# Four PSUM banks for the turned context, and work moved between ScalarE, VectorE and GpSimd in a decoder layer

## Chip, cores and metric

The kernel runs on all 8 cores of one Trainium2 chip. The metric is the time of one execution in device microseconds, that of the slowest core. Each core computes 64 of the 512 query rows by itself; no core sends anything to another.

## What is computed

One decoder layer on x (2 x 256 x 512) with a context (2 x 512 x 512): causal self-attention of 32 heads of 16, cross-attention of one head of 512 with RMS-normed context, queries and keys, and a feed-forward block whose activations are rounded to 8-bit codes; a layer norm without weights follows each. Cut to what matters:

```python
q, k, v = (heads(x @ W.T + b) for W, b in ((Wq, bq), (Wk, bk), (Wv, bv)))
att = softmax(where(causal, q @ k.T / 4, -inf))
x = layernorm(x + merge(att @ v) @ Wo.T + bo)

fn = rmsnorm(ctx, fn_w)
Q, K = rmsnorm(x @ xWq.T + xbq, qn_w), rmsnorm(fn @ xWk.T + xbk, kn_w)
x = layernorm(x + softmax(Q @ K.T / sqrt(512)) @ fn)

qg, sg = codes(bf16(x) * inv_gate)
qu, su = codes(bf16(x) * inv_up)
inter = bf16(clip(silu(qg @ w_gate.T * sg * s_wgate) * (qu @ w_up.T * su * s_wup), -10, 10))
qi, si = codes(inter * inv_inter)
x = layernorm(x + qi @ w_down.T * si * s_wdown)
```

`codes` divides each row by its largest magnitude / 127 and rounds.

## The kernel before

The program has one stream of instructions per engine, written out by hand in `decoder_core`; semaphores (`done`, `loaded`) order the engines among each other, and each engine runs its own stream strictly in order. Rows of 64 queries with 512 features are held folded, as 128 partitions x 256.

SyncE issues all loads in one queue, in the order of lines 180 to 196: two parts of `first` (x and half of Wk; ScalarE issues the other two), `small` (columns of features, selectors, and from column `MASK` on the 384 columns of the causal masks), `rest`, `wq`, `wv`, `ctx_rows`, `xwk`, `rows`, `wo`, `xwq`, then what the feed-forward block needs.

The stages, with the names that the steps below use:

- Self-attention. TensorE makes keys (`keys`, L213), queries (L355) and values (`values`, L248, and `values_from_parts`, L242, from parts rounded to fp32r). VectorE spreads the queries over the heads (`spread_queries`, L629) and masks the scores of 8 groups of 4 heads (`mask_scores`, L638); ScalarE takes the exponents (`exps`, L503). The two halves of v are copied from PSUM by VectorE (L713) and ScalarE (L567). The probabilities are transposed on TensorE (`turn_probs`, L264), copied to SBUF by VectorE or ScalarE (`turn`, L646 and L511), and multiplied with v (`mix`, L277). `rden` (L726) holds the reciprocal denominators; `spread_rden` (L255) and `own_rden` (L734) bring them into the layout of the result, and `select_heads` (L662) applies them.
- Context. ScalarE sums the squares of `ctx_rows` (L521), GpSimd scales the rows (`fn`, L859), TensorE transposes them (`turn_context`, L281), four blocks of 512 columns through two PSUM banks in turn. ScalarE rounds each block to fp32r (`context_high`, L518), and VectorE takes the remainder (`context_low`, L650). The cross weights xwk are split the same way: the high part on ScalarE (`cross_weights_high`, L514), the low part on GpSimd (L863).
- Cross keys. `cross_keys` (L311) multiplies both parts in 48 products, spread between the steps of the self-attention. Squares of the keys (`key_squares`, L531), their sum over features (`square_sum`, L683, and `key_norms`, L328), and the weighted keys (`weigh_keys`, L673) follow. `weigh_context` (L657) multiplies the context in place by its norm weights, for the attended rows later.
- Output projection, first layer norm (`statistics`, `cross_stats`, L341), cross queries (L407), their transposes (L414), cross scores (L419), their scale `kappa` (L593), softmax (L775 on), attended rows (L439), second layer norm.
- Feed-forward block. The rows are scaled, their largest magnitude `am` found (L792), rounded (L799 to L802), transposed (L452), clipped into `quant_t` (L805); gate and up products (L460) follow, then the gate's arithmetic on VectorE (L811 to L818) and ScalarE (L607 to L610), codes again (L825, L826), the down product (L475) and the last layer norm. `x3` (L809) is the normalised input for the last sum. GpSimd multiplies the gate and up weights `gu` (L870) by their scales as soon as x2 is there, and the down weights (L874) right behind.

`keep_busy` (L204) issues products of zeros into an unused bank while TensorE would otherwise wait; their number at each place stands in line 40.

## Time and profile before

| | us |
|---|---|
| three timed runs | 87.11, 88.41, 89.57 |
| their median | 88.41 |
| the profiled execution | 87.65 |
| its slowest span (core 3) | 85.9 |
| its fastest span (core 0) | 83.9 |

The span runs from a core's first to its last instruction; the time of the execution holds some 1.75 us more around the slowest of them. In the rows below, PE is TensorE's product and PEld its weight load, DVE is VectorE, ACT is ScalarE, POOL is GpSimd, SPq SyncE's queue of issues. The clock is the granted one as a share of 2.4 GHz: 1.00 or 0.50, or a mean of both over a stretch. A timeline row merges instructions of one kind: start, duration from the first start to the last end, engine, line, operation, tile written <- tiles read, shape, count, and in brackets the idle time of the engine just before and who ended it.

### The profile page before, as it was taken

To read this page: it belongs to the slowest core of one execution; us is meant where nothing else is said; L and a number is where in the kernel's file an instruction comes from. 1 tells how busy PE (TensorE), PEld (TensorE's weight loads), DVE (VectorE), ACT (ScalarE), POOL (GpSimd) and SP (SyncE) were. 2 spreads that over 40 slices of the span, in tenths; PEclk is the share of its full clock that TensorE was granted. 3 is DMA by queue.
4 is the path that set the end of the run, shared out by engine and by line. 5 is a ranking of instruction groups with operands and counts; after the bars stand their busy time and mean duration, and the time that the engine had idled before them with its cause. 6 is when DMAs were issued, how large, how long until landed. Compare 5 with 4: busy or idle time off the path is not lost.

```text
span 85.9 us, 1243 instructions; the slowest of 8 cores (83.9 to 85.9 us)
## 1 busy us (share of the span) xinstructions
PE 70.7 (82%) x437; PEld 47.5 (55%) x437; DVE 42.4 (49%) x134; ACT 32.9 (38%) x95; POOL 25.7 (30%) x35
## 2 busy tenths in 40 slices
PE   0099899799988577999989999979699985997930
PEld 0078686343665354676766686626365963974520
DVE  0023000535955909999974726990314378257330
ACT  2322322277999999723203033035340202211020
POOL 6600000099926940950000008999000000000000
PEclk9999999999999999999999999999999999579999
DMA  0999999899999998999400000000000000000001
GB/s 15 321 192 273 338 332 340 282 347 367 320 363 359 297 132 274 252 115 251 69 8 0 0 0 0 0 0 0 0 0 8 0 0 0 0 0 0 0 0 61
DMA packets 2885, 11.41 MB, mean 133 GB/s; under 512 B 320, under 2 KB 704, under 8 KB 1984
## 3 DMA queue, kind: packets, MB, share of 16 engines
q1 hardware_dynamic: 2592, 10.82, 43.1%
q10 hardware_dynamic: 288, 0.52, 2.6%
q8 instruction: 3, 0.05, 0.3%
q14 instruction: 2, 0.02, 0.0%
HBM read 11.21 MB, written 0.13 MB: 132 GB/s over the span
## 4 chain that ended last, share of the span: by engine, by line
PE 30%; DVE 23%; DMA 19%; ACT 18%; issue 4%; SPq 3%; DVEq 0%; ACTq 0%
DMA ctx_rows_sb<-ctx_rows 19%; ACT probs_sb L503 8%; PE bank L311 7%; PE bank L319 5%; PE bank L206 5%; PE bank L460 4%; SPq L178 3%; DVE fn_hl_sb L650 3%; ACT junk_sb L521 3%; DVE fn_sb L657 3%; PE bank L439 2%; DVE wv_sb L683 2%; DVE probs_t_sb L646 2%; PE bank L341 2%; DVE first_sb L673 2%
## 5 line engine op out<-in xcount | busy, mean ns | idle before, releaser
L311 PE MATMUL bank<-fn_hl_sb,xwk_hl_sb 128*128 128x512 f32 x48 | 13.0, 409 | 0.0
L870 POOL TENSOR_TENSOR gu_sb<-gu_sb,s_gu_rows_sb 128x512 f32<-128x512 f32 x4 | 5.9, 1504 | 14.2 <-DVE x_sb L677 14.2
L311 PEld LDWEIGHTS bank<-fn_hl_sb,xwk_hl_sb 128*128 128x128 f32 x48 | 8.5, 188 | 2.7 <-issue 0.8
L210 PE MATMUL bank<-first_sb 128*128 128x256 f32 x16 | 5.4, 511 | 4.5 <-DMA first_sb<-first 4.5
L856 POOL TENSOR_TENSOR fn_hl_sb<-wv_sb,fn_hl_sb 128x512 fp32r<-128x512 f32 x4 | 5.0, 1277 | 13.6 <-ACT fn_hl_sb L494 13.6
L206 PE MATMUL bank<-zeros_sb 128*128 128x256 bf16 x66 | 8.6, 275 | 0.0
L206 PEld LDWEIGHTS bank<-zeros_sb 128*128 128x128 bf16 x66 | 6.4, 104 | 1.8 <-issue 1.1
L210 PEld LDWEIGHTS bank<-first_sb 128*128 128x128 f32 x16 | 4.2, 270 | 5.3 <-DMA first_sb<-first 4.5
L503 ACT ACTIVATE probs_sb<-probs_sb,neg_max_sb 128x128 f32<-128x128 f32 (+1 forms) x16 | 7.0, 442 | 0.0
L638 DVE CUSTOM_DVE_ANT_0 probs_sb<-bank,small_sb 128x128 f32<-128x128 f32 (+1 forms) x16 | 4.8, 354 | 3.6 <-PE bank L231 3.6
L863 POOL TENSOR_TENSOR xwk_hl_sb<-xwk_sb,xwk_hl_sb 128x512 fp32r<-128x512 f32 x4 | 5.0, 1272 | 3.5 <-ACT xwk_hl_sb L494 3.5
L531 ACT ACTIVATE wv_sb<-bank,small_sb 128x512 f32<-128x512 f32 x4 | 2.7, 686 | 7.2 <-PE bank L311 7.2
L490 ACT ACTIVATE st_sb<-st_sb 128x1 f32<-128x1 f32 x3 | 0.9, 294 | 11.4 <-DVE st_sb L691 11.4
L859 POOL TENSOR_TENSOR fn_sb<-ctx_rows_sb,ctx_rms_sb 128x512 f32<-128x512 f32 x4 | 4.1, 1050 | 2.2 <-ACT ctx_rms_sb L491 2.2
L707 DVE COPY q_rows_sb<-bank 128x128 f32<-128x128 f32 x2 | 0.5, 286 | 7.7 <-PE bank L319 7.7
L231 PE MATMUL bank<-k_t_sb,q_heads_sb 64*128 64x128 f32 (+1 forms) x32 | 3.7, 348 | 0.5 <-issue 0.5
L248 PE MATMUL bank<-wv_sb,first_sb 128*128 128x512 f32 x8 | 4.0, 618 | 0.0
L702 DVE TENSOR_TENSOR x_hl_sb<-first_sb,x_hl_sb 128x128 fp32r<-128x128 f32 x4 | 1.0, 288 | 5.9 <-ACT x_hl_sb L494 5.9
L210 PE MATMUL bank<-first_sb,rest_sb 128*128 128x256 f32 x16 | 3.7, 386 | 0.2 <-DMA rest_sb<-rest 0.2
L673 DVE TENSOR_SCALAR first_sb<-bank,small_sb,qkw_sb 128x512 f32<-128x512 f32 x4 | 3.2, 804 | 1.2 <-ACT wv_sb L531 1.2
L460 PE MATMUL bank<-gu_sb,quant_t_sb 128*64 128x128 f32 x32 | 3.5, 409 | 0.4 <-DVE quant_t_sb L805 0.4
L277 PE MATMUL bank<-probs_t_sb,v_sb 128*64 128x256 f32 (+1 forms) x32 | 3.5, 337 | 0.4 <-DVE probs_t_sb L646 0.3
(154 smaller groups left out, 128.0 us busy)
## 6 DMA issues: line engine op xcount, KB each, us to landing
wq_sb<-wq SPq DMA_DIRECT2D x1, 1024.0 KB, 10.6
wv_sb<-wv SPq DMA_DIRECT2D x1, 1024.0 KB, 13.4
ctx_rows_sb<-ctx_rows SPq DMA_DIRECT2D x1, 1024.0 KB, 15.9
xwk_sb<-xwk SPq DMA_DIRECT2D x1, 1024.0 KB, 19.0
wo_sb<-wo SPq DMA_DIRECT2D x1, 1024.0 KB, 21.9
xwq_sb<-xwq SPq DMA_DIRECT2D x1, 1024.0 KB, 24.7
gu_sb<-w_gate_up SPq DMA_DIRECT2D x1, 1024.0 KB, 29.1
rows_sb<-rows SPq DMA_DIRECT2D x1, 704.0 KB, 20.4
```

Source lines behind the costliest of these rows:

```text
L206: pe.matmul(dst[:, 0:2 * P], zeros[:].to_broadcast([P, P]), zeros[:].to_broadcast([P, 2 * P]), start=True, stop=True)
L210: return pe.matmul(k_bank[c][:, 0:L], w_keys(k, c), x_t(k), start=(k == 0), stop=(k == KC - 1))
L311: ins = pe.matmul(x_bank[f % 2][:], xwk_hl[:, s, k, block(f)], fn_hl[:, m, k], start=(i == 0), stop=(i == len(steps) - 1))
L319: ins = pe.matmul(dst[side(g), 0:F2], stationary, moving[:, half(g)], start=first_one, stop=last_one)
L460: ins = pe.matmul(dst[side(g), 0:I2], quant_t[:, w, b, h], gu[:, 2 * h + b, w * I + g * I2:w * I + (g + 1) * I2], start=(b, h) == (0, 0), ...
L503: ins = act.activation(probs[:, n, place], probs[:, n, place], ACT.Exp, scale=-1.0, bias=neg_max[:, n, kt:kt + 1], accum_out=den[:, n, kt: ...
L638: ins = dve.tensor_tensor_reduce(probs[:, n, place], s_bank[n % 4][:, place], small[:, m], scale=-1.0, scalar=LOWEST, op0=ALU.add, op1=ALU ...
L673: dve.tensor_scalar(kw[:, f], x_bank[f % 2][:], column(XBK + f), qkw[:, f:f + 1], ALU.add, ALU.mult)\
L856: pool.tensor_tensor(wv_hl[:, 1, k], wv[:, k], f32(wv_hl[:, 0, k]), ALU.subtract).then_inc(done["wv_lo"], 1)
L859: pool.tensor_tensor(fn[:, s, :, 0:F2], ctx_rows[:, s].rearrange("p (g f) -> p g f", g=2), ctx_rms[:, s:s + 1].unsqueeze(2).to_broadcast([ ...
L863: pool.tensor_tensor(xwk_hl[:, 1, k], xwk[:, k], f32(xwk_hl[:, 0, k]), ALU.subtract).then_inc(done["xwk_lo"], 1)
L870: pool.tensor_tensor(gu[:, k], gu[:, k], s_gu_rows[:], ALU.mult).then_inc(done["gu_scaled"], 1)
```

## The change

- The turned context gets four banks (`ctx_bank`) instead of two, so its four blocks are transposed in one go, behind the first two `turn_probs`, and no block waits for `context_low`. The bank of `spread_rden` becomes bank 1, which is also the bank of block 0, so `spread_rden` waits for the first `context_low`.
- Both halves of v are copied by VectorE (`copy_values`). VectorE also rounds blocks 2 and 3 of xwk, ahead of `rden`; GpSimd takes their low parts behind it, and its second low part waits for `rden`.
- VectorE spreads three of the four query groups ahead of the first mask; TensorE puts the queries ahead of the last key product.
- The masks leave `small` and are loaded behind `wv`; they are a load of 128 rows x 1536 bytes, and `small` shrinks from 520 to 136 columns.
- `weigh_context(3)` moves from behind `weigh_keys(2)` to ahead of x1. The transposes of the cross queries move ahead of `key_norms(0)`.
- GpSimd scales `gu` once the cross scores are summed, and `down` once both `quant_t` are there.
- More products of zeros: 25 instead of 22 ahead of the quantiser's statistics, 10 instead of 6 behind them, 2 new ones behind the transposes, 8 instead of 4 ahead of the second codes. (The first two numbers stand as NORM_BUSY and QUANT_BUSY.)

```diff
...
-SOFTMAX_BUSY, NORM_BUSY, QUANT_BUSY, INNER_BUSY = 8, 22, 6, 14
+SOFTMAX_BUSY, NORM_BUSY, QUANT_BUSY, TURN_BUSY, INNER_BUSY, CODES_BUSY = 8, 25, 10, 2, 14, 8
...
-MASK = DELTA + HALF
-SMALL = MASK + 3 * P
+SMALL = DELTA + HALF
...
-        t_bank, x_bank, mix_bank, spread_bank = bank[4:6], [bank[7], bank[6]], bank[2:4], bank[0]
+        t_bank, x_bank, mix_bank, spread_bank = bank[4:6], [bank[7], bank[6]], bank[2:4], bank[1]
+
+        ctx_bank = [bank[1], bank[0], bank[7], bank[6]]
...
+            load("masks", masks[:], a["masks"])
...
                 if d == 0:
                     pe.wait_ge(done["fn"], ST)
-                    pe.wait_ge(done["v_dve"], 1)
-                if d == 1:
-                    pe.wait_ge(done["v_act"], 1)
+                    pe.wait_ge(done["masked"], QUADS - 2)
                 if d >= 2:
-                    pe.wait_ge(done["fn_lo"], d - 1)
+                    pe.wait_ge(done["v_copied"], d - 1)
                 for s in range(ST):
-                    ins = pe.transpose(x_bank[d % 2][:, block(s)], fn[:, s, d // 2, block(d % 2)], ident[:])
+                    ins = pe.transpose(ctx_bank[d][:, block(s)], fn[:, s, d // 2, block(d % 2)], ident[:])
...
-                        pe.wait_ge(done["xwk_hi"], KC)
+                        pe.wait_ge(done["xwk_hi"], 2)
+                        pe.wait_ge(done["xwk_hi_dve"], 2)
...
-            keys(3)
+
+            for k in range(KC - 1):
+                key_product(3, k)
             pe.wait_ge(loaded["wq"], 16)
             for k in range(KC):
                 ins = by_half(q_bank, x_own(k), wq[:, k], k == 0, k == KC - 1)
             ins.then_inc(done["q_summed"], 1)
+            key_product(3, KC - 1).then_inc(done["k_summed"], 1)
...
-            turn_context(0)
-            turn_context(1)
+            for d in range(KC):
+                turn_context(d)
             mix(0)
             turn_probs(2)
             turn_probs(3)
+            pe.wait_ge(done["fn_lo"], 1)
             spread_rden()
-            turn_context(2)
-            turn_context(3)
             mix(1)
...
-            pe.wait_ge(done["ones"], 1)
-            key_norms(0)
             for b in range(BLOCKS):
                 pe.wait_ge(done["xq"], b + 1)
                 pe.transpose(xqt_bank[b][:, 0:P], xq[:, block(b)], ident[:]).then_inc(done["xq_turned"], 1)
+            pe.wait_ge(done["ones"], 1)
+            key_norms(0)
...
+            keep_busy(TURN_BUSY, busy_bank)
...
-            keep_busy(4, busy_bank)
+            keep_busy(CODES_BUSY, busy_bank)
...
-            act.wait_ge(done["v_summed"], 2)
-            copy(v[:, 1], v_bank[1][:]).then_inc(done["v_act"], 1)
             exps(6)
             exps(7)
-            context_high(0)
-            context_high(1)
+            for d in range(KC - 1):
+                context_high(d)
             turn(2)
-            cross_weights_high(2)
-            cross_weights_high(3)
-            context_high(2)
-            context_high(3)
+            context_high(KC - 1)
             turn(4)
...
+            def copy_values(t):
+                dve.wait_ge(done["v_summed"], t + 1)
+                dve.tensor_copy(v[:, t], v_bank[t][:]).then_inc(done["v_copied"], 1)
...
-            spread_queries(0)
+            for c in range(KC - 1):
+                spread_queries(c)
             mask_scores(0)
             mask_scores(1)
-            spread_queries(1)
-            dve.wait_ge(done["v_summed"], 1)
-            dve.tensor_copy(v[:, 0], v_bank[0][:]).then_inc(done["v_dve"], 1)
+            spread_queries(KC - 1)
+            copy_values(0)
             mask_scores(2)
             mask_scores(3)
-            spread_queries(2)
             mask_scores(4)
             mask_scores(5)
-            spread_queries(3)
+            copy_values(1)
             mask_scores(6)
             mask_scores(7)
 
             turn(0)
             turn(1)
+
+            dve.wait_ge(loaded["xwk"], 16)
+            for k in (2, 3):
+                dve.tensor_copy(xwk_hl[:, 0, k], xwk[:, k]).then_inc(done["xwk_hi_dve"], 1)
             dve.wait_ge(done["exp"], QUADS)
             own(dve.reciprocal(rden[:].rearrange("p n h -> p (n h)"), den[:].rearrange("p n h -> p (n h)")))
             dve.tensor_tensor(spread[:], small[:, DELTA:DELTA + HALF].unsqueeze(1).to_broadcast([P, QUADS * KT, HALF]),
                               rden[:].rearrange("p n h -> p (n h)").unsqueeze(2).to_broadcast([P, QUADS * KT, HALF]), ALU.mult)\
                .then_inc(done["rden"], 1)
             context_low(0)
-            context_low(1)
             turn(3)
+            for d in range(1, KC):
+                context_low(d)
             dve.wait_ge(done["spread"], 1)
             dve.tensor_tensor(own_rden[:], spread_bank[:, 0:KC * TQ].rearrange("p (n i) -> p n i", i=HALF).unsqueeze(2)
                               .to_broadcast([P, KC * KT, QH, HALF]),
                               small[:, SEL:SEL + QH].unsqueeze(1).unsqueeze(3).to_broadcast([P, KC * KT, QH, HALF]), ALU.mult)\
                .then_inc(done["own_rden"], 1)
-            context_low(2)
-            context_low(3)
...
+            weigh_context(3)
...
-            weigh_context(3)
...
-                pool.wait_ge(done["xwk_hi"], k + 1)
+                if k < 2:
+                    pool.wait_ge(done["xwk_hi"], k + 1)
+                if k == 1:
+
+                    pool.wait_ge(done["rden"], 1)
+                if k == 2:
+                    pool.wait_ge(done["xwk_hi_dve"], 2)
                 pool.tensor_tensor(xwk_hl[:, 1, k], xwk[:, k], f32(xwk_hl[:, 0, k]), ALU.subtract).then_inc(done["xwk_lo"], 1)
             pool.wait_ge(loaded["rows"], 16)
             pool.tensor_tensor(xbo[:], rows[:, ROW_X:ROW_X + F2], rows[:, ROW_BO:ROW_BO + F2], ALU.add).then_inc(done["xbo"], 1)
-            pool.wait_ge(done["x2"], BLOCKS)
+            pool.wait_ge(done["sc_summed"], 1)
             pool.wait_ge(loaded["gu"], 16)
             pool.wait_ge(loaded["s_gu"], 32)
             for k in range(KC):
                 pool.tensor_tensor(gu[:, k], gu[:, k], s_gu_rows[:], ALU.mult).then_inc(done["gu_scaled"], 1)
+            pool.wait_ge(done["quant_t"], 2)
...
```

TensorE from the first transposed probabilities to the first cross keys: `probs_sb` are transposed probabilities, `fn_sb` the context's transposes, `probs_t_sb,v_sb` a `mix`, `spread_sb` the denominators, `fn_hl_sb,xwk_hl_sb` the cross keys. Before:

```order
L264 MATMUL bank<-ident_sb,probs_sb 128x128 x6
L291 MATMUL bank<-ident_sb,fn_sb 128x128 x8
L277 MATMUL bank<-probs_t_sb,v_sb 64x256 x2
L277 MATMUL bank<-probs_t_sb,v_sb 64x128 x2
L264 MATMUL bank<-ident_sb,probs_sb 128x128 x6
L255 MATMUL bank<-spread_sb,small_sb 64x256 x2
L291 MATMUL bank<-ident_sb,fn_sb 128x128 x8
L277 MATMUL bank<-probs_t_sb,v_sb 64x256 x2
L277 MATMUL bank<-probs_t_sb,v_sb 64x128 x2
L264 MATMUL bank<-ident_sb,probs_sb 128x128 x6
L311 MATMUL bank<-fn_hl_sb,xwk_hl_sb 128x512 x12
```

The same place in the changed kernel:

```order
L267 MATMUL bank<-ident_sb,probs_sb 128x128 x6
L292 MATMUL bank<-ident_sb,fn_sb 128x128 x16
L280 MATMUL bank<-probs_t_sb,v_sb 64x256 x2
L280 MATMUL bank<-probs_t_sb,v_sb 64x128 x2
L267 MATMUL bank<-ident_sb,probs_sb 128x128 x6
L258 MATMUL bank<-spread_sb,small_sb 64x256 x2
L280 MATMUL bank<-probs_t_sb,v_sb 64x256 x2
L280 MATMUL bank<-probs_t_sb,v_sb 64x128 x2
L267 MATMUL bank<-ident_sb,probs_sb 128x128 x6
L313 MATMUL bank<-fn_hl_sb,xwk_hl_sb 128x512 x12
```

The second eight context transposes moved ahead of the first `mix`.

TensorE between the last cross keys and the cross scores: `wv_sb,ones_sb` is `key_norms` (the squares lie in the tile of wv), `xq_sb` the transposes of the cross queries, `first_sb,xq_t_sb` the cross scores (the weighted keys lie in the tile of `first`), `st_sb,both_sb` the norm of the queries. Before:

```order
L311 MATMUL bank<-fn_hl_sb,xwk_hl_sb 128x512 x4
L319 MATMUL bank<-wv_sb,ones_sb 64x256 x2
L414 MATMUL bank<-ident_sb,xq_sb 128x128 x2
L319 MATMUL bank<-first_sb,xq_t_sb 64x256 x4
L424 MATMUL bank<-st_sb,both_sb 128x1
```

The same place in the changed kernel:

```order
L313 MATMUL bank<-fn_hl_sb,xwk_hl_sb 128x512 x4
L416 MATMUL bank<-ident_sb,xq_sb 128x128 x2
L321 MATMUL bank<-wv_sb,ones_sb 64x256 x2
L321 MATMUL bank<-first_sb,xq_t_sb 64x256 x4
L428 MATMUL bank<-st_sb,both_sb 128x1
```

The transposes and the norms changed places.

GpSimd from the low parts of the cross weights to its end, with what each waits for. Before:

```order
L863 TENSOR_TENSOR xwk_hl_sb<-xwk_sb,xwk_hl_sb 128x512 [waits xwk_hi] x4
L865 TENSOR_TENSOR xbo_sb<-rows_sb 128x256 [waits loaded_rows]
L870 TENSOR_TENSOR gu_sb<-gu_sb,s_gu_rows_sb 128x512 [waits loaded_s_gu,loaded_gu,x2]
L870 TENSOR_TENSOR gu_sb<-gu_sb,s_gu_rows_sb 128x512 x3
L874 TENSOR_TENSOR down_sb<-down_sb,s_down_rows_sb 128x512 [waits loaded_s_down,loaded_down]
L874 TENSOR_TENSOR down_sb<-down_sb,s_down_rows_sb 128x512
```

The same place in the changed kernel:

```order
L876 TENSOR_TENSOR xwk_hl_sb<-xwk_sb,xwk_hl_sb 128x512 [waits xwk_hi]
L876 TENSOR_TENSOR xwk_hl_sb<-xwk_sb,xwk_hl_sb 128x512 [waits rden,xwk_hi]
L876 TENSOR_TENSOR xwk_hl_sb<-xwk_sb,xwk_hl_sb 128x512 [waits xwk_hi_dve]
L876 TENSOR_TENSOR xwk_hl_sb<-xwk_sb,xwk_hl_sb 128x512
L878 TENSOR_TENSOR xbo_sb<-rows_sb 128x256 [waits loaded_rows]
L883 TENSOR_TENSOR gu_sb<-gu_sb,s_gu_rows_sb 128x512 [waits loaded_s_gu,loaded_gu,sc_summed]
L883 TENSOR_TENSOR gu_sb<-gu_sb,s_gu_rows_sb 128x512 x3
L888 TENSOR_TENSOR down_sb<-down_sb,s_down_rows_sb 128x512 [waits loaded_s_down,loaded_down,quant_t]
L888 TENSOR_TENSOR down_sb<-down_sb,s_down_rows_sb 128x512
```

The work is the same; the second low part, `gu` and `down` each wait for a later event.

## Rows read from the trace of the kernel before

**Rows 1.** Spans and mean granted clock of the cores.

```profile
core 3: 85.9 us, clock 0.980
...
core 6: 85.5 us, clock 0.994
core 7: 85.7 us, clock 0.980
```

**Rows 2.** Chain of waits, core 3: start, us, what ended last.

```profile
3.79 15.93 DMA ctx_rows_sb<-ctx_rows
...
30.02 0.48 ACT v_sb L494
...
32.28 0.26 DVE rden_sb L726
...
56.70 0.65 PE bank L319 x4
...
57.98 1.08 PE bank L319 x8
```

**Rows 3.** Chain of waits, core 6, the load that starts it.

```profile
4.10 16.74 DMA ctx_rows_sb<-ctx_rows
```

**Rows 4.** Timeline of the tail, core 3.

```profile
71.68 0.53 PE L452 MATMUL bank<-ident_b_sb,quant_sb 128*128 128x128 bf16 x4 [0.56 <-DVE quant_sb L800]
...
83.75 0.34 SPq L198 DMA_DIRECT2D y_rows<-y_sb  x1
```

**Rows 5.** Timeline of the tail, core 6.

```profile
72.79 0.53 PE L452 MATMUL bank<-ident_b_sb,quant_sb 128*128 128x128 bf16 x4 [0.56 <-DVE quant_sb L800]
73.11 0.76 DVE L805 TENSOR_SCALAR quant_t_sb<-bank 128x256 f32<-128x256 bf16 x2
...
74.03 0.41 DVE L677 TENSOR_SCALAR x_sb<-z_sb,st_sb 128x256 f32<-128x256 f32 x1
...
75.27 0.35 DVE L811 TENSOR_SCALAR gated_sb<-bank,st_sb 128x128 f32<-128x128 f32 x1 [0.83 <-ACT e_gate_sb L607]
...
75.58 1.74 PE L206 MATMUL bank<-zeros_sb 128*128 128x256 bf16 x14
...
76.08 0.29 DVE L815 TENSOR_TENSOR gated_sb<-gated_sb,sig_sb 128x128 f32<-128x128 f32 x1
...
83.31 0.34 SPq L198 DMA_DIRECT2D y_rows<-y_sb  x1
```

**Rows 6.** Stretch of core 3: us, PE busy (count), granted clock, DMA share, GB/s.

```profile
74.00:75.00 1.00, 1.00 (x13) 0.50 0.00 0
```

**Rows 7.** Timeline, core 3, 28 to 50 us.

```profile
28.82 1.02 DVE L646 COPY probs_t_sb<-bank 128x384 f32<-128x384 f32 x2
...
34.96 1.22 DVE L734 TENSOR_TENSOR own_rden_sb<-bank,small_sb 128x1024 f32<-128x1024 f32 x1
...
47.38 0.68 DVE L683 TENSOR_TENSOR wv_sb<-wv_sb 128x512 f32<-128x512 f32 x1
...
48.43 0.43 DVE L686 BATCH_NORM_STATS2 st_sb<-x_sb 128x6 f32<-128x256 f32 x1
49.45 0.65 PEld L341 LDWEIGHTS bank<-st_sb,dup_sb 128*128 128x128 f32 x4
```

**Rows 8.** Timeline, core 3, 51 to 60 us.

```profile
51.79 5.90 POOL L870 TENSOR_TENSOR gu_sb<-gu_sb,s_gu_rows_sb 128x512 f32<-128x512 f32 x4 [14.22 <-DVE x_sb L677]
...
53.34 1.52 DVE L657 TENSOR_TENSOR fn_sb<-fn_sb,fnw_rows_sb 128x512 f32<-128x512 f32 x1
...
54.78 1.77 DVE L683 TENSOR_TENSOR wv_sb<-wv_sb 128x512 f32<-128x512 f32 x1
55.12 1.20 PE L311 MATMUL bank<-fn_hl_sb,xwk_hl_sb 128*128 128x512 f32 x4
...
57.28 0.44 PE L414 MATMUL bank<-ident_sb,xq_sb 128*128 128x128 f32 x2
...
57.65 2.49 POOL L874 TENSOR_TENSOR down_sb<-down_sb,s_down_rows_sb 128x512 f32<-128x512 f32 x2
```

More of the change, by code:

```diff
@@ L133, in decoder_core @@
                   [f"first{k}" for k in range(KC)] +
-                  "rest wq small rows wv ctx fnw xwk wo xwq gu down s_gu s_down".split()}
+                  "rest wq small masks rows wv ctx fnw xwk wo xwq gu down s_gu s_down".split()}
         done = sems("zeros eps fold ones qkw k_summed q_summed q_rows q_turned k q scored masked exp "
-                    "x_hi x_lo wv_hi wv_lo v_summed v_dve v_act rden spread own_rden turned even odd mixed attn "
-                    "rms fn fn_w fn_turned fn_hi fn_lo xwk_hi xwk_lo xk_summed k_sq k_acc kw ks_summed kappa xbo "
+                    "x_hi x_lo wv_hi wv_lo v_summed v_copied rden spread own_rden turned even odd mixed attn "
+                    "rms fn fn_w fn_turned fn_hi fn_lo xwk_hi xwk_lo xk_summed k_sq k_acc kw ks_summed kappa xbo xwk_hi_dve "
                     "o_summed stats stats_both var rstd x2 x2_turned x2_t_act x2_t_dve xq_summed xq xq_turned xq_t_act xq_t_dve "
@@ L633, in mask_scores @@
             def mask_scores(n):
+                if n == 0:
+                    dve.wait_ge(loaded["masks"], 16)
                 dve.wait_ge(done["scored"], n + 1)
                 for kt, place in places:
-                    m = slice(MASK + place.start, MASK + place.stop)
-                    ins = dve.tensor_tensor_reduce(probs[:, n, place], s_bank[n % 4][:, place], small[:, m], scale=-1.0,
+                    ins = dve.tensor_tensor_reduce(probs[:, n, place], s_bank[n % 4][:, place], masks[:, place], scale=-1.0,
                                                    scalar=LOWEST, op0=ALU.add, op1=ALU.min, accum_out=neg_max[:, n, kt:kt + 1])
                 ins.then_inc(done["masked"], 1)
+            def copy_values(t):
+                dve.wait_ge(done["v_summed"], t + 1)
+                dve.tensor_copy(v[:, t], v_bank[t][:]).then_inc(done["v_copied"], 1)
             def turn(n):
@@ L901, in key_order, with constants @@
                          for b in range(KT) for j in range(PER_BATCH) for i in range(HALF)])
-    def constants(r):
-        order = key_order(r)
-        late = [np.where(order[None, b * P:(b + 1) * P] > order[P - HALF:P + HALF].reshape(KT, HALF, 1)[b], MASKED, 0.0) for b in range(KT)]
+    def constants():
         heads = (np.arange(P)[:, None] % QROWS) // HD == np.arange(QH)[None, :]
@@ L908, in constants, with masks @@
         delta = np.arange(P)[:, None] % HALF == np.arange(HALF)[None, :]
-        return np.concatenate([heads, heads * ATT_SCALE, spread, delta, np.tile(late[0], (QH, 1)), np.zeros((P, P)), np.tile(late[1], (QH, 1))],
-                              axis=1)
+        return np.concatenate([heads, heads * ATT_SCALE, spread, delta], axis=1)
+    def masks(r):
+        order = key_order(r)
+        late = [np.where(order[None, b * P:(b + 1) * P] > order[P - HALF:P + HALF].reshape(KT, HALF, 1)[b], MASKED, 0.0) for b in range(KT)]
+        return np.concatenate([np.tile(late[0], (QH, 1)), np.zeros((P, P)), np.tile(late[1], (QH, 1))], axis=1).astype(np.float32)
     x, ctx_in = np.asarray(x), np.asarray(ctx_4096)
@@ L930 @@
             "first": np.concatenate([x_cols, wk[:, :, 0:F2]], axis=2).transpose(1, 0, 2),
-            "small": np.concatenate([features, constants(n % PER_BATCH)], axis=1).astype(np.float32),
+            "small": np.concatenate([features, constants()], axis=1).astype(np.float32),
+            "masks": masks(n % PER_BATCH),
             "rows": np.concatenate([folded(m) for m in (x[b][queries], L0_attn_bo, L0_xattn_Wq_b, L0_ffn_inv_gate, L0_ffn_inv_up,
```

5 lines of the change are left out of this document (3 added, 2 removed).

## The prediction

> **What bounds the kernel now.** I read the list of cores first. The profiled execution took 87.65 us, its slowest span (core 3) 85.9, so 1.75 lies around the span. Core 3 had a granted clock of 0.980, core 7 too with 85.7; core 6 had 0.994 with 85.5 [rows 1]. Cores with different troubles stand close together. The profile's own time is 0.76 below the median of the three runs shown, 88.41 (87.11 to 89.57).
>
> Then the chain of waits of core 3 [rows 2]. The load of ctx_rows lands at 19.72 and ScalarE runs without a gap from there to the last softmax exponent, which releases `rden` on VectorE at 32.28. VectorE then runs without a gap until it frees the last `mix` of TensorE; TensorE runs from there, then VectorE is last once more, ahead of TensorE's key norms at 56.70 and the cross scores at 57.98. From there the chain is a sequence of small steps over three engines. On core 6 the load lands at 20.84 [rows 3], 1.1 us later than on core 3, and that alone makes core 6 late.
>
> Last, the timelines of the tail. From the quantised transposes (L452) to the issue of the last store core 3 takes 83.75 - 71.68 = 12.07 us [rows 4], core 6 takes 83.31 - 72.79 = 10.52 [rows 5]. On core 3 the granted clock is 0.50 between 74 and 75, that is 1.2 GHz [rows 6]; just ahead of L452 TensorE had been idle for 0.56 [rows 4]. A fall there costs 1.55 us. Core 6 had none.
>
> **Part 1: ScalarE is relieved.** The copy of the second half of v (0.48) leaves the gapless run ahead of the last two exponents [rows 2], so `rden` comes 0.48 earlier. VectorE takes that copy in a stretch where it waits for scores. The two roundings of cross weights leave ScalarE behind the exponents and run on VectorE behind the first two probability copies, which end at 28.82 + 1.02 = 29.84 [rows 7]. No row shows such a cast on VectorE; the nearest, a 128x512 tensor_tensor from SBUF to SBUF (L683), takes 0.68 [rows 7]. Two of them end at 31.2, and `rden` cannot start before 31.8: cover 0.6. Were each held as long as the worst such row, 1.77 [rows 8], they would end at 33.4, so the price lies between 0 and 1.6; I take 0, by the nearest row.
>
> **Part 2: four banks.** All sixteen transposes now run before the first `mix`, so ScalarE need not wait for `fn_lo` to round the context. VectorE, however, still does the same list of work from `rden` to the last `turn`, in another order. It is the list that bounds, so nothing is gained beyond the 0.48: the first cross keys come earlier, but the `mix` behind them waits for VectorE's `turn(5)`. One thing is lost: `own_rden`, 1.22 [rows 7], used to have two context operations behind it; now the instruction that waits for its result follows at once, and its last tenths stand exposed. Between 0 and 0.2; I take 0.10.
>
> **Part 3: weigh_context(3) earlier.** It moves ahead of x1, at the price of an uncontended multiply, 0.68 [rows 7]. bn_stats, now 48.43 to 48.86, then ends at 49.54, and TensorE begins to load for the statistics at 49.45 [rows 7]. Cost 0 to 0.2; I take 0.10.
>
> **Part 4: the gate weights leave the stretch before the cross scores.** Now GpSimd multiplies gu from 51.79 to 57.69, and beside it VectorE's two multiplies of two SBUF operands take 1.52 and 1.77 [rows 8] instead of 0.68. In the changed order weigh_context(3) is gone from here and square_sum(2) is alone. What is late next is TensorE itself: its last four cross-key products end at 55.12 + 1.20 = 56.32 [rows 8]. The xq transposes start there instead of at 57.28, 0.96 earlier. But key_norms(0), which lay in front of them, now lies between them and the scores: 0.40 for the two transposes (0.44 less the overlap of two records), 0.58 (57.28 - 56.70) for the norms [rows 2, 8]; scores at 57.30 instead of 57.98. Gain 0.68. GpSimd then scales gu behind the cross scores, some 5 us that end before the normalisation of the quantiser's input; the VectorE work beside it has at most one SBUF operand. I cost that at 0; if one bn_stats were held, up to 0.4.
>
> **Part 5: down is scaled behind the quantisation.** This part works against the change. Today L874 (two multiplies, 2.49) runs at 57.65, where VectorE has no work of two SBUF operands [rows 8]. Now it is released when the second quant_t ends, at 73.11 + 0.76 = 73.87 in core 6's times [rows 5], and would run from 73.87 to 75.12 and from 75.12 to 76.36. VectorE's L815 multiplies two SBUF operands and would start at 76.08 [rows 5]. If x3 (L677, 74.03) passes freely, L815 waits 0.3. If x3 is held as well, to 75.12, it runs to 75.53, L811 slips from 75.27 by 0.26, GpSimd's second multiply slips behind x3 to 76.78, and L815 loses 0.70. If x3 goes first, GpSimd ends at 76.93 and L815 loses 0.85. Bounds 0 and 0.85; I take 0.65, since both contended rows show a long hold.
>
> The Trainium skill, "SBUF — State Buffer", section "Who interferes with whom", states this as a lock: a VectorE instruction with two SBUF inputs, or a tensor_scalar in a two-port mode, waits out a whole GpSimd instruction that reads SBUF, and the other way round. The two long rows agree with its first half; no row shows the second. By that half x3 clashes too, the price is 0.70 to 0.85, and the time would be 87.0 to 87.2.
>
> **Part 6: dummies, masks, order of the start.** Three more dummies ahead of the quantiser's `am`, four behind it, two behind the transposes, four more ahead of the codes. Fourteen take 1.74 [rows 5], 0.124 each; the four behind `am` take 0.50 and go into the idle 0.56 ahead of L452 [rows 4]. Price 0 at 2.4 GHz, where all of them fit by about 0.1; what they buy is that TensorE no longer idles there. The masks move no byte across ctx_rows, since what small loses (384 of 520 columns) is loaded behind wv; 128 more rows of a load may delay ctx_rows by 0 to 0.2, I take 0.05. TensorE gets rest, wq and wv, and VectorE the queries, somewhat sooner, but ScalarE waits for ctx_rows [rows 2], so this is worth nothing.
>
> **The sum** on the late core without a fall, core 6: 85.5 - 0.48 + 0.10 + 0.10 - 0.68 + 0.65 + 0.05 = 85.24. Core 3 ends at 85.9 - 0.48 + 0.20 - 0.68 + 0.05 = 85.0 even if its clock falls as now (its products then end after GpSimd has finished), and earlier if not. So the slowest span is 85.24, and with 1.75 around it the time is 87.0 us: 0.7% below the profiled execution, 1.6% below the median. A median that much higher fits a fall on a late core (85.5 + 1.55 + 1.75 = 88.8); filled idle time should make that rarer.
>
> **Rivals.**
> A, slower. The clock falls on a late core all the same, and the longer dummy runs stand in its way. For it: two of eight cores had 0.980 [rows 1], and part 5 opens 0.65 us of idle TensorE behind the fourteen dummies of the gate. Against it: the idle of 0.56 ahead of L452 is nearly gone. A fall behind L452 costs 1.55: 88.55. If the clock is at 1.2 GHz already when the ten dummies behind `am` run, they take 2.48 instead of 1.24 and hold the transposes by some 1.1 more: 89.65, slower than before. The point from which it decides is whether the stretch at 1.2 GHz begins before L452.
> B, faster. GpSimd's scaling of down does not meet VectorE, or only for a moment: 87.0 - 0.65 = 86.35. For it: in the tail VectorE's operations are short and lie apart [rows 5]. Against it: L657 and L683 beside L870 [rows 8].
> C, the change does not do what it says up front. The casts are held by GpSimd's first low part of the cross weights and push `rden`, or VectorE's new order stalls: the gain of 0.48 goes, 87.5. For it: the cover of 0.6 is thinner than one hold (1.77 - 0.68 = 1.09). Against it: only one GpSimd operation is near.
>
> **How the numbers follow.** Forecast 0.48, own range 86.5 to 87.5; A 0.15; B 0.25; C 0.12. The landing of ctx_rows differs by 1.1 us between two cores and will differ between runs. I take 85.7 to 88.8, which leaves out the far end of A and a little below B. About 2% is what a measurement of this kernel can tell from no change: under 86.64 counts as faster, over 90.2 as slower. Faster takes most of B and the low edge of the forecast: 0.28. Slower is the far end of A and a little more: 0.08. Within 2%: 0.64.
>
> **What would show it.** Right: `rden` 0.4 to 0.5 nearer to the landing of ctx_rows; the last `mix` 0.3 to 0.5 nearer; square_sum(2) at 0.68 and the scores about 0.9 earlier; L815 late by 0.3 to 0.85 beside GpSimd's down; no granted clock of 0.50 in the tail. Wrong: the gate's multiplies at their old distances from quant_t (B), a fall on a late core (A), casts over 1 us (C), or a slowest core that is late for a reason not named here.

## The result and the profile after

The changed kernel takes 87.02 us (median of 20 executions, 86.42 to 90.83), the kernel before 88.31 (20, 87.11 to 89.57). The ratio is 0.9908, 95% interval [0.988, 0.9937]: 0.9% faster, too little to count at 2%. The two medians lie further apart (1.5%), because ratios here (and, below, the medians of e7 and e11 and the table on the masks) leave out executions in which one die was over 1% longer at a lower clock, and the kernel before has many of those; why is shown below. The profiled execution took 87.07 us with a slowest span of 85.3, so 1.77 lies around the span. Spans and mean granted clocks, to be held against [rows 1]:

```profile
core 3: 85.1 us, clock 1.000
core 4: 83.9 us, clock 0.987
core 5: 85.3 us, clock 0.994
core 6: 84.7 us, clock 1.000
```

No core of 0.980 is among the eight. The slowest core, 5, is late from the start: ctx_rows lands there at 21.82, and on core 6 of the kernel before it landed at 20.84 [rows 3]. Its timeline from 30 to 34 us (start, duration, engine, line, operation, names, and in brackets the idle time before and what ended it) answers to [rows 2, 7]:

```profile
30.42 1.84 DVE L732 CAST xwk_hl_sb<-xwk_sb 128x512 fp32r<-128x512 f32 x2
30.52 1.47 POOL L876 TENSOR_TENSOR xwk_hl_sb<-xwk_sb,xwk_hl_sb 128x512 fp32r<-128x512 f32 x1
...
33.28 0.49 ACT L508 ACTIVATE probs_sb<-probs_sb,neg_max_sb 128x256 f32<-128x256 f32 x1
...
33.90 0.25 DVE L734 RECIPROCAL rden_sb<-den_sb 128x16 f32<-128x16 f32 x1 [1.63 <-ACT probs_sb L508]
```

The two casts overlap GpSimd's work and take 1.84 together, but VectorE still idles 1.63 before `rden`, which waits for ScalarE's last exponent. The first stretch is now 33.90 - 21.82 = 12.08; it was 12.56. The timeline of the same core from 54 to 59 us answers to [rows 8]:

```profile
55.08 0.68 DVE L688 TENSOR_TENSOR wv_sb<-wv_sb 128x512 f32<-128x512 f32 x1
...
56.86 1.19 PE L313 MATMUL bank<-fn_hl_sb,xwk_hl_sb 128*128 128x512 f32 x4
56.97 0.49 DVE L774 TENSOR_TENSOR xq_sb<-bank,rows_sb 128x128 f32<-128x128 f32 x2 [1.21 <-PE bank L321]
...
57.89 0.38 PE L416 MATMUL bank<-ident_sb,xq_sb 128*128 128x128 f32 x2
...
58.20 0.28 ACT L499 ACTIVATE xq_t_sb<-bank 128x128 f32<-128x128 f32 x1 [0.19 <-PE bank L416]
58.20 0.20 PEld L321 LDWEIGHTS bank<-wv_sb,ones_sb 128*64 128x64 f32 x4 [0.17 <-issue]
...
58.68 1.03 PE L321 MATMUL bank<-first_sb,xq_t_sb 128*64 128x256 f32 x8
```

square_sum(2) is back at 0.68, VectorE now waits 1.21 for the cross queries where it was late before, and the key norms load while ScalarE copies the turned queries; the cross scores follow at 58.68. The tail, to be held against [rows 4, 5]:

```profile
72.33 0.53 PE L456 MATMUL bank<-ident_b_sb,quant_sb 128*128 128x128 bf16 x4
...
73.49 2.55 POOL L888 TENSOR_TENSOR down_sb<-down_sb,s_down_rows_sb 128x512 f32<-128x512 f32 x2 [6.98 <-DVE quant_t_sb L812]
73.57 1.34 DVE L682 TENSOR_SCALAR x_sb<-z_sb,st_sb 128x256 f32<-128x256 f32 x1
...
74.83 0.34 DVE L818 TENSOR_SCALAR gated_sb<-bank,st_sb 128x128 f32<-128x128 f32 x1
...
75.62 0.57 DVE L822 TENSOR_TENSOR gated_sb<-gated_sb,sig_sb 128x128 f32<-128x128 f32 x1
...
83.13 0.35 SPq L201 DMA_DIRECT2D y_rows<-y_sb  x1
```

The idle 0.56 ahead of the quantised transposes is gone. Beside GpSimd's scaling of down, x3 takes 1.34 for 0.41 and the two-operand multiply 0.57 for 0.29.

The stretches repeat from core to core and kernel to kernel within some 0.05 us (core 2 of before, with 13.09 to `rden`, is the exception), so a table carries most of what follows. Each number is the median over the eight cores of one profile, in us, from start to start of the instructions named: from ScalarE's first square of ctx_rows to `rden`; to the last attention output; to the scaled cross scores (scn); to the quantised transposes; to the issue of the last store. The last column is the median over cores of the whole.

```
                        rden   attention  scn    quant  store | whole
before                  12.55  12.84      15.88  10.67  10.52 | 62.46
changed                 12.06  12.97      14.79  10.67  10.80 | 61.29
e1  masks back          12.06  12.97      14.79  10.66  10.79 | 61.27
e2  masks on ACT        12.06  12.97      14.78  10.67  10.79 | 61.28
e3  dummies old         12.07  12.97      14.79  10.67  10.80 | 61.29
e4  dummies only        12.54  12.85      15.87  10.67  10.52 | 62.46
e5  changed again       12.07  12.97      14.79  10.66  10.79 | 61.28
e6  down early          12.06  12.97      14.80  10.66  10.52 | 61.00
e7  gu old              12.06  12.96      14.79  10.66  10.79 | 61.28
e8  v on ACT            12.55  12.96      14.79  10.67  10.79 | 61.76
e9  norms first         12.07  12.97      15.41  10.67  10.79 | 61.90
e10 both back           12.07  12.98      15.61  10.67  10.79 | 62.12
e11 weigh late          12.07  12.97      14.79  10.67  10.79 | 61.30
e12 best                11.55  12.97      14.77  10.67  10.52 | 60.50
```

(Cores with a fall of the clock are longer in the last stretch: 12.07 and 11.96 on cores 3 and 7 of before, 11.86 to 12.08 on three cores of e3; the rows "before" and "e3" give the others.) From the landing to the last store the change is worth 62.46 - 61.29 = 1.17 us. The slowest spans without a fall of the clock differ by only 85.5 - 85.3 = 0.2, core 6 of before against core 5 of the changed kernel. What is left to explain: the later landing, the parts of the 1.17, and the wide spread of the kernel before.

### The profile page after: what moved, and what is told of

Same layout as the page of the kernel before. It is cut to its first block, busy times and chain, and to the rows that moved or that the text cites. A ratio compares the mean times of both kernels' runs of the same rounds, so it can differ in the third digit from the quotient of the medians.

```text
span 85.3 us, 1274 instructions; the slowest of 8 cores (83.5 to 85.3 us)
## 1 busy us (share of the span) xinstructions
PE 68.9 (81%) x450; PEld 47.3 (56%) x450; DVE 44.3 (52%) x137; ACT 31.7 (37%) x92; POOL 25.1 (29%) x35
## 2 busy tenths in 40 slices
DMA packets 3029, 11.41 MB, mean 134 GB/s; under 512 B 336, under 2 KB 976, under 8 KB 2128
## 4 chain that ended last, share of the span: by engine, by line
PE 31%; DVE 20%; DMA 20%; ACT 17%; SPq 5%; issue 4%; DVEq 0%; ACTq 0%
DMA ctx_rows_sb<-ctx_rows 20%; PE bank L313 9%; ACT probs_sb L508 8%; PE bank L321 7%; SPq L180 5%; ACT junk_sb L526 3%; PE bank L209 3%; DVE fn_hl_sb L655 2%; PE bank L465 2%; PE bank L443 2%; PE bank L343 2%; DVE fn_sb L662 2%; DVE own_rden_sb L743 1%; DVE own_sums_sb L668 1%; DVE probs_t_sb L651 1%
## 5 line engine op out<-in xcount | busy, mean ns | idle before, releaser
L883 POOL TENSOR_TENSOR gu_sb<-gu_sb,s_gu_rows_sb 128x512 f32<-128x512 f32 x4 | 4.9, 1266 | 22.1 <-PE bank L321 22.1
L209 PE MATMUL bank<-zeros_sb 128*128 128x256 bf16 x79 | 10.2, 274 | 0.0
L209 PEld LDWEIGHTS bank<-zeros_sb 128*128 128x128 bf16 x79 | 7.6, 103 | 1.8 <-issue 0.9
L639 DVE CUSTOM_DVE_ANT_0 probs_sb<-bank,masks_sb 128x128 f32<-128x128 f32 (+1 forms) x16 | 4.8, 354 | 2.9 <-PE bank L234 2.9
L888 POOL TENSOR_TENSOR down_sb<-down_sb,s_down_rows_sb 128x512 f32<-128x512 f32 x2 | 2.6, 1296 | 7.0 <-DVE quant_t_sb L812 7.0
L499 ACT ACTIVATE k_t_sb<-bank,small_sb 128x256 f32<-128x256 f32 x4 | 1.8, 473 | 6.5 <-PE bank L213 6.5
L280 PEld LDWEIGHTS bank<-probs_t_sb,v_sb 128*64 128x64 f32 x32 | 2.2, 136 | 3.2 <-DVE attn_sb L671 2.3
```

The costliest lines, as they stand in the source:

```text
L209: pe.matmul(dst[:, 0:2 * P], zeros[:].to_broadcast([P, P]), zeros[:].to_broadcast([P, 2 * P]), start=True, stop=True)
L280: ins = pe.matmul(sums, v[:, k, n * QROWS:(n + 1) * QROWS], probs_t[:, n % 4, k * 2 * P:(k + 2) * P if k == 0 else 3 * P], start=(k == 0), ...
L639: ins = dve.tensor_tensor_reduce(probs[:, n, place], s_bank[n % 4][:, place], masks[:, place], scale=-1.0, scalar=LOWEST, op0=ALU.add, op1 ...
L883: pool.tensor_tensor(gu[:, k], gu[:, k], s_gu_rows[:], ALU.mult).then_inc(done["gu_scaled"], 1)
```

## The experiments

e1 to e4 ran on one chip, e5 to e8 on a second, e9 to e12 on a third, and the kernel before beside them on each.

### Why does ctx_rows land later?

e1 undoes the masks' own load in the changed kernel:

```diff
-SMALL = DELTA + HALF
+MASK = DELTA + HALF
+SMALL = MASK + 3 * P
...
-        masks = sb("masks", [3 * P])
+        masks = small[:, MASK:SMALL]
...
-            load("masks", masks[:], a["masks"])
...
```

> The changed kernel with the masks put back into small. In the changed kernel's profile the latest core has ctx_rows at 21.82 us, in the one before at 20.84. Theory M (loading the masks apart costs that 1 us): ctx_rows lands at 20.8 to 21.0 on the latest core again and the time falls from 87.0 to about 86.1. Rival V (the landing merely varies between executions): the latest landing stays as likely at 21.8 as at 20.8 and the median stays at 87.0 (within 0.2).

Measured on the first chip: 86.02 us (85.57 to 86.14), latest landing 20.40. The time is theory M's, the landing is earlier than either theory had it. But the changed kernel's 87.0 was measured elsewhere, so this alone does not decide.

e2 keeps the masks apart and takes their load off SyncE's queue:

```diff
             load("wv", wv[:], a["wv"])
-            load("masks", masks[:], a["masks"])
             load("ctx", ctx_rows[:], a["ctx_rows"])
...
+            act.dma_start(masks[:], a["masks"]).then_inc(loaded["masks"], 16)
             act.preload_act_table_set("natural_log_exp_and_others")
```

> The changed kernel with the masks loaded on ScalarE's queue, behind first[1] and first[3], so that SyncE issues ctx_rows at 4.1 us again and not at 4.95. If the slot on SyncE's queue is what delays ctx_rows (theory M, by the issue): landing 0.8 us earlier, time 86.2. If the bytes in smaller pieces delay it (theory M, by the transfer) or nothing does (rival V): landing as in the changed kernel, 87.0; ScalarE's table load comes 0.8 us later, which nothing waits for before 5.9 us.

Measured on the first chip too: 86.39 (86.04 to 86.44), with the same 61.28 of work behind the landing as e1. SyncE issued ctx_rows at 3.5 to 4.2, as in e1, and still the first square started at 20.43 on the mean of the cores, against 20.06 in e1. So the slot on SyncE's queue is not it: 0.37 remain without it, and e3 below, which has the masks on SyncE's queue on the same chip, starts at 20.45, as good as level with e2.

e5 is the changed kernel once more, on the second chip.

> The changed kernel itself, beside the next ones, for a second profile of its landings. Theory M (masks apart cost 1 us): ctx_rows lands again about 1 us later on the mean of the cores than with the masks in small (20.06 there), at 20.5 to 21.1, and the time is 86.9 to 87.1; from the landing to the last store 61.3 us on every core. Rival V: mean landing below 20.3.

Measured: 86.85; its first squares start at 20.77 on the mean. On the same chip three kernels with the masks in small (e6, e7, e8) have 20.44 to 20.57. Taking the whole of the table off each kernel's median, what is left is the landing and what lies around the span:

```
             masks in small                  masks apart
first chip   e1 24.75, e4 24.71              e2 25.11
second chip  e6 25.16, e7 24.98, e8 25.03    e5 25.56
third chip   e11 24.90, e12 24.81            e9 25.08, e10 25.21
```

On every chip the kernels with the masks apart lie higher, by 0.2 to 0.6, some 0.4; the chips themselves differ by up to 0.5. The landings of the profiles agree. The first squares, on the mean of the cores, start at 20.06 and 20.12 with the masks in small and at 20.43 and 20.45 with the masks apart on the first chip; at 20.44 to 20.57 and at 20.77 on the second; at 20.07 and 20.13 and at 20.47 and 20.52 on the third: 0.2 to 0.45 later. So theory M holds in its sign, at less than half of the 1.0 that two single profiles suggest; the rest is left to rival V. Of the cause, one thing can be read. The line on the DMA packets of core 5 of the changed kernel, and then that of core 5 of e1:

```profile
DMA packets 3029, 11.41 MB, mean 134 GB/s; under 512 B 336, under 2 KB 976, under 8 KB 2128
```

```profile
DMA packets 2885, 11.41 MB, mean 136 GB/s; under 512 B 320, under 2 KB 704, under 8 KB 1984
```

The bytes are the same, the packets 144 more, and 272 more of them are under 2 KB; e2 has 3029 as well. The Trainium skill, "DMA: Bandwidth & Descriptors", section "Why small descriptors are slow (HBM only)", names a fixed cost of each packet; the sign agrees, the kernels of 3029 packets being the slower ones, and no run here shows the size of that cost. That the packets make the 0.4 is a guess that was not tried.

### Where does the spread of the kernel before come from?

e3 is the changed kernel with the old counts of dummies, e4 the kernel before with the new ones:

```diff
-SOFTMAX_BUSY, NORM_BUSY, QUANT_BUSY, TURN_BUSY, INNER_BUSY, CODES_BUSY = 8, 25, 10, 2, 14, 8
+SOFTMAX_BUSY, NORM_BUSY, QUANT_BUSY, TURN_BUSY, INNER_BUSY, CODES_BUSY = 8, 22, 6, 0, 14, 4
```

> The changed kernel with the dummy matmuls of before (22, 6, 0, 14, 4 for 25, 10, 2, 14, 8). Theory C (a part of the measured gain of 1.3 us is that TensorE's clock no longer falls in the tail): stretches at 0.50 behind 72 us show again on some cores, at 1.5 us each, and the median rises by 0.4 to 0.8 us, to 87.4 to 87.8. Rival P (the whole gain is path): no core of the profile longer by a fall, median 87.0.

> The kernel before with the dummy counts of the changed kernel alone (25, 10, 2, 14, 8). Theory C: no stretch at 0.50 on any core, and the median falls from 88.3 to about 87.6 (the latest core of the profile without a fall, 85.5, and 2.15 around it). Rival P: dummies bring nothing, 88.3; or they lie in the way of the quantisation's turns and it is slower by up to 0.5.

Both ran on the first chip. In e3 the stretch at 0.50 is back on cores 3, 4 and 5 of the profile; here core 4, whose quantised transposes start at 71.45 (us, PE busy (count), granted clock, DMA share, GB/s):

```profile
70.44:71.44 1.00, 0.45 (x5) 1.00 0.00 0
...
72.00:73.00 1.00, 0.66 (x8) 0.77 0.00 0
73.00:74.00 1.00, 1.00 (x14) 0.50 0.00 0
74.00:75.00 1.00, 1.00 (x13) 0.50 0.00 0
```

and the same core of e4, whose transposes start at 71.89, where TensorE is busy for 0.92 of the microsecond ahead of them and not for 0.45:

```profile
70.86:71.86 1.00, 0.92 (x9) 1.00 0.00 0
...
72.00:73.00 1.00, 0.86 (x10) 1.00 0.00 0
73.00:74.00 1.00, 1.00 (x22) 1.00 0.00 0
74.00:75.00 1.00, 1.00 (x17) 1.00 0.00 0
```

The idle 0.56 ahead of the transposes stands on all eight cores of e3, and five of them do not fall: it goes with the falls, but does not decide alone where one comes. All four counts were changed at once, so which of them takes the falls away is open.

A core with such a fall shows a mean clock of 0.97 to 0.98 in the list of an execution. With the old counts that is 12 of 48 cores in e3's six executions, and 58 of 360 in the 45 executions of the kernel before on the three chips; with the new counts it is none of 48 in e4, and 5 of 664 in the 83 executions of the changed kernel and the others. Of the kernel before, 33 of 45 executions have at least one such core; their medians are 88.60, 88.56 and 88.25 on the three chips, those of the others 87.25, 87.66 (a single one) and 87.11. e4 came to 87.17 (86.90 to 87.43): its stretches are those of before to 0.01, and it takes as long as the executions of before without a fall; its ratio to the kernel before, 0.9963 [0.9916, 1.001], shows no gain on the path. Theory C holds in its mechanism, though its 87.6 was 0.4 too high: the new dummies shorten nothing, they take the falls away. e3 came to 86.89 (86.20 to 87.42), which looks like rival P, but its base is not 87.0: on the same chip e2, of the same whole and with the masks apart too, has 86.39. The falls thus cost e3 0.5 in the median, within the 0.4 to 0.8 of theory C, whose 87.4 to 87.8 stood on the wrong base; on its three cores one costs 1.07 to 1.29 (last stretch 11.86 to 12.08 for 10.79).

### What are the parts of the 1.17?

e8 gives ScalarE the second half of v back (masks in small):

```diff
             exps(5)
+            act.wait_ge(done["v_summed"], 2)
+            copy(v[:, 1], v_bank[1][:]).then_inc(done["v_act"], 1)
             exps(6)
...
-            copy_values(1)
...
```

> Masks in small, and the second half of the values copied by ScalarE again, ahead of the exponentials of quad 6. Theory S (ScalarE's instruction stream sets the stretch from the landing to rden): 12.06 to 12.54, the copy's 0.48, time 86.5. Rival: VectorE's new copies and casts set the stretch, then nothing changes, 12.06, 86.0.

Measured: 12.06 to 12.55, nothing else; 86.79 us. Theory S by the stretch, to the hundredth; its time of 86.5 was counted from the first chip's 86.02, and this chip lies higher.

e6 moves the scaling of down ahead (masks in small):

```diff
+            pool.wait_ge(done["x2"], BLOCKS)
+            pool.wait_ge(loaded["down"], 16)
+            pool.wait_ge(loaded["s_down"], 16)
+            for k in range(I // P):
+                pool.tensor_tensor(down[:, k], down[:, k], s_down_rows[:], ALU.mult).then_inc(done["down_scaled"], 1)
             pool.wait_ge(done["sc_summed"], 1)
...
-            pool.wait_ge(done["quant_t"], 2)
-            pool.wait_ge(loaded["down"], 16)
...
```

> Masks in small, and the down weights scaled right behind x2 instead of behind the quantised activations; compared with masks in small alone (86.02; 61.27 from the landing to the last store). Theory L (the tail is 0.28 longer because this scaling holds two operations of VectorE): quantised turns to last store 10.79 to 10.52, all before it as it was, time 85.75. Rival N (the hold only moves): the scaling now holds the copy of x2_t or the weighing of the cross keys, last attention output to cross scores 14.79 to 15.1 or more, time 86.0 to 86.4.

Measured: the tail 10.52 again, all else as it was (scn 14.80); 86.16 us (86.04 to 86.60), on the chip where e7, with a whole of 0.28 more, takes 86.26. The stretch shows the 0.28; a difference of 0.10 between two kernels of a few executions each, whose landings differ too, can neither confirm nor deny it. In its tail, core 0, x3 and the multiply are back at their own durations:

```profile
71.55 0.41 DVE L680 TENSOR_SCALAR x_sb<-z_sb,st_sb 128x256 f32<-128x256 f32 x1
...
73.60 0.29 DVE L820 TENSOR_TENSOR gated_sb<-gated_sb,sig_sb 128x128 f32<-128x128 f32 x1
```

Theory L by the stretch; the time of 85.75 was missed, as in e8 it was counted from the first chip's 86.02. square_sum(2) is now held to 1.52 beside the scaling, and VectorE has the room for it.

e7, e11, e10 and e9 take the 1.09 of the third stretch apart. e7 scales the gate weights behind x2 again, e11 puts weigh_context(3) back, e10 does both, e9 puts the key norms ahead of the turns (e7 and e11 with the masks in small, e9 and e10 with the masks apart):

```diff
-            pool.wait_ge(done["sc_summed"], 1)
+            pool.wait_ge(done["x2"], BLOCKS)
```

```diff
             square_sum(1)
-            weigh_context(3)
...
             weigh_keys(2)
+            weigh_context(3)
             square_sum(2)
```

```diff
+            pe.wait_ge(done["ones"], 1)
+            key_norms(0)
             for b in range(BLOCKS):
                 pe.wait_ge(done["xq"], b + 1)
...
-            pe.wait_ge(done["ones"], 1)
-            key_norms(0)
```

> Masks in small, and the gate weights scaled behind x2 again, as in the kernel before; the down weights stay behind the quantised activations. From the last attention output to the cross scores the kernel before took 15.88, the changed one 14.79. Theory G (the scaling's hold on VectorE is the whole 1.1): 15.9 again, time 87.1. Theory O (turning the cross queries ahead of the key norms brings a part of it): the scaling costs only a part, the 0.68 of the forecast, 15.5, time 86.7.

> Masks in small, and weigh_context(3) behind the second weighing of the keys again, while the gate weights stay behind the cross scores. Theory H: VectorE has 1.21 us of idling in front of the cross queries, the 0.69 goes into it, 14.79 stays, time 86.0 to 86.4. Rival (each of the two has its own price): 14.79 to 15.4, time 86.7 to 87.0.

> The changed kernel (masks apart) with the gate weights scaled behind x2 and weigh_context(3) behind the second weighing of the keys, both as before; the turns stay ahead of the norms. Theory H (the scaling's hold costs VectorE only when weigh_context(3) stands in the same stretch; one of the two alone is covered by its 1.2 us of idling): 14.79 to 15.9 or 16.0, time 88.0. Theory O (order of turns and norms): 14.79 to 15.5 at most, time 87.6.

> The changed kernel (masks apart) with the key norms of block 0 ahead of the turns of the cross queries again. Theory O (this order is worth something by itself): the turns queue behind 0.65 us of norms and the stretch from the last attention output to the cross scores goes from 14.79 to 15.1 to 15.4, time 87.2 to 87.4. Theory H (the whole 1.1 of that stretch is VectorE's): 14.79 to 14.9, time 86.9 to 87.0.

Measured, to scn: e7 14.79 (86.26 us; both theories fell), e11 14.79 (86.20), e10 15.61 (87.33; between its two theories), e9 15.41 (86.98; the stretch is theory O's, the time would be theory H's, but both were counted from another chip's 87.0). Each of the two edits on VectorE's side is free alone, and both together cost 0.82. VectorE of e10, core 0, shows it:

```profile
53.23 1.52 DVE L662 TENSOR_TENSOR fn_sb<-fn_sb,fnw_rows_sb 128x512 f32<-128x512 f32 x1
54.68 1.77 DVE L688 TENSOR_TENSOR wv_sb<-wv_sb 128x512 f32<-128x512 f32 x1
56.38 0.47 DVE L774 TENSOR_TENSOR xq_sb<-bank,rows_sb 128x128 f32<-128x128 f32 x2
```

Two held multiplies leave no gap ahead of the cross queries. In e7 only one is held, and 0.38 of idle time is left:

```profile
54.30 1.52 DVE L686 TENSOR_TENSOR wv_sb<-wv_sb 128x512 f32<-128x512 f32 x1
56.20 0.49 DVE L772 TENSOR_TENSOR xq_sb<-bank,rows_sb 128x128 f32<-128x128 f32 x2 [0.38 <-PE bank L321]
```

The order on TensorE is worth 0.62 by itself. In e9, core 0, the norms come first and TensorE then idles while ScalarE copies the turned queries:

```profile
56.79 0.65 PE L321 MATMUL bank<-wv_sb,ones_sb 128*64 128x256 f32 x4
57.37 0.44 PE L418 MATMUL bank<-ident_sb,xq_sb 128*128 128x128 f32 x2
58.07 1.08 PE L321 MATMUL bank<-first_sb,xq_t_sb 128*64 128x256 f32 x8 [0.26 <-ACT xq_t_sb L499]
```

With the turns first the norms stand in that wait. 0.82 and 0.62 do not add: in this stretch the kernel before has all three undone, and it lies 1.09 above the changed one. Theory H holds for the pair, with 0.82 and not the whole 1.1; theory O holds beside it, 0.01 above its 15.1 to 15.4.

### The version that follows

e12 has the masks in small, down scaled behind x2, and a third cast of the cross weights on VectorE:

```diff
             exps(4)
-            cross_weights_high(1)
             exps(5)
...
-            for k in (2, 3):
+            for k in (1, 2, 3):
                 dve.tensor_copy(xwk_hl[:, 0, k], xwk[:, k]).then_inc(done["xwk_hi_dve"], 1)
...
```

> Masks in small, the down weights scaled right behind x2, and one more of the cross weights (k = 1) rounded by VectorE instead of ScalarE. Theory S (ScalarE's stream sets the stretch from the landing to rden, and VectorE's 1.35 us of idling ahead of rden takes the third cast): 12.06 to 11.54, tail 10.52, 60.5 from landing to last store, time 85.5 to 85.7. Rival C (VectorE's casts are now late, held by GpSimd): rden not earlier or up to 0.5 later, 12.06 to 12.5, time 86.1 to 86.6.

Measured on the third chip: 85.33 us, ratio to the kernel before 0.976 [0.9706, 0.9813]. 11.55, 10.52 and 60.50 are theory S to 0.02; the time is 0.17 under its 85.5 to 85.7. The casts of core 7:

```profile
30.29 1.11 DVE L729 CAST xwk_hl_sb<-xwk_sb 128x512 fp32r<-128x512 f32 x3
32.05 0.26 DVE L731 RECIPROCAL rden_sb<-den_sb 128x16 f32<-128x16 f32 x1 [0.65 <-ACT probs_sb L508]
```

Three take 1.11 where GpSimd is nearly out of the way, and 0.65 of idle time is still there. It beats the kernel before by 2.4%, 1.9 to 2.9 by the interval, so that 2% is not clearly passed; against the changed kernel's whole it has 0.79 less, and the 0.2 to 0.6 of the masks.

## Why the prediction came out, step by step

The forecast was 87.0, the result 87.02. Some of its steps were right, others off in opposite directions, and that they met at 87.0 is luck.

- **v leaves ScalarE, -0.48.** Measured -0.49 in the table, and +0.49 when undone (e8). Casts at 0: this came out, on a cover that the forecast had too thin. It put 0.6 between the casts and `rden`; the idle time ahead of `rden` is 1.17 to 1.63 on the eight cores of the changed kernel. The hold that rival C names did come: the two casts took 1.84 on core 5, beside GpSimd's first low part, and 0.75 on core 7, where that part had ended at 31.43, and `rden` was late on neither.

```profile
31.62 0.75 DVE L732 CAST xwk_hl_sb<-xwk_sb 128x512 fp32r<-128x512 f32 x2
```

- **Four banks, +0.10 for own_rden.** 12.84 to 12.97, so +0.13, and `own_sums` starts just as `own_rden` ends (39.11). The gain was rightly put at nothing, as far as a row can show it (no run undid the banks alone): TensorE waits for turn(5) ahead of `mix`. The rows of the changed kernel's core 5:

```profile
37.90 1.21 DVE L743 TENSOR_TENSOR own_rden_sb<-bank,small_sb 128x1024 f32<-128x1024 f32 x1
39.15 0.42 DVE L668 TENSOR_TENSOR own_sums_sb<-bank,own_rden_sb 128x256 f32<-128x256 f32 x1
...
41.81 0.87 PE L280 MATMUL bank<-probs_t_sb,v_sb 128*64 128x256 f32 x8 [1.18 <-DVE probs_t_sb L651]
```

- **weigh_context(3) ahead of x1, +0.10.** Measured 0: from the last `mix` to the first product of the statistics it is 6.25 in both profiles. This part also had a price the other way: e10 against e7 shows that without the move the scaling behind x2 would cost 0.82.
- **Gate weights and order, -0.68.** The step that was mis-sized: this and the one before gave -1.09 where -0.58 was forecast. The start of the turns was foreseen, 0.18 short: 0.96 earlier forecast, 1.14 measured from the last `mix` (13.85 to 12.71), since the turns start 0.16 ahead of the end of the last cross keys' record. The failed part is "key_norms(0), which lay in front of them, now lies between them and the scores", charged with 0.58 on top of 0.40 for the turns: from the turns to the scores it is 0.79 (57.89 to 58.68) and not 0.98, against 0.70 without the norms (57.28 to 57.98) [rows 2, 8]. The norms run in ScalarE's copy, for which the scores had waited anyway. The scaling at its new place costs nothing, as forecast (10.67 in both).
- **Down behind the quantisation, +0.65.** Mis-sized as well: +0.28. That x3 is held was right (0.41 to 1.34), and by the Trainium skill, "SBUF — State Buffer", section "Who interferes with whom", a tensor_scalar in a two-port mode is held like one of two SBUF operands; the row agrees. What failed is the chain behind: x3 ended at 74.91, L818 was not late at 74.83, and GpSimd's two multiplies took 2.55 together as against 2.49, so the second did not slip behind x3. L822 ended at 76.19, some 0.15 after GpSimd's record ends at 76.04, and that is 0.28 late. The forecast has 0.3 for a case of its own, that x3 passes freely; the size came without that condition. Rival B, nothing, is excluded by e6.
- **Masks, +0.05.** Missed: 0.2 to 0.6 by the runs on equal chips. The step that failed is the bound of 0.2 on what 128 more rows of a load, with no byte more, may delay ctx_rows.
- **Dummies, 0 on the path, and falls rarer.** Right on both counts, by e4 and e3; rival A did not come in the profile (no 0.50 between 72 and 76 on any core), and two of the changed kernel's 20 executions have a core at 0.98. What the forecast did not say is how much of the gap between the medians this would be: the median of the kernel before is an execution with a fall.

On the path the terms of the forecast add up to -0.31 without the masks, and -1.17 was measured. That the time was hit all the same comes from the landing, later by 0.98 on the latest cores of the two profiles: some 0.4 of that are the masks, the rest is put down to differences between executions and chips, which the forecast had in its range and not in its sum. On one chip the sum closes: e2 (86.39) lies 0.86 under the first chip's executions of the kernel before without a fall (87.25), e5 (86.85) 0.81 under the second chip's single one (87.66), and 1.17 less some 0.4 is 0.8.

## What to carry to other kernels

Two edits that use the same slack are tried together as well as apart: undoing either one showed nothing here, undoing both cost 0.82. Between two single profiles only stretches behind a common event can be subtracted; landings of loads need several executions on one chip. And where a kernel's executions fall into two groups, look for the stretch at a lower clock on single cores before the path is worked on: the idle time ahead of it may be all that has to be filled.
